# Multiplying x by layer 0's weights before the adjacency in a four-layer graph network kernel

**Profile.** One profiled execution on the slowest core, in us unless ns is written; L12 is line 12 of the kernel. 1 busy time (PEld: TensorE's weight loads), 2 busy tenths in 40 slices (PEclk: granted clock), 3 DMA queues, 4 the chain that ended last, 5 costly groups with the idle time before them and its releaser, 6 DMA issues.

```text
span 971.6 us, 8116 instructions
## 1 busy us (share of the span) xinstructions
PE 947.0 (97%) x2638; PEld 456.1 (47%) x2638; DVE 725.9 (75%) x1133; ACT 220.1 (23%) x807; POOL 177.9 (18%) x105
## 2 busy tenths in 40 slices
PE   4999999999999999999999999999999999999997
PEld 1344444444444545545454444444444444444455
DVE  3579788887777776677767777777777977777764
ACT  0447655465111111111101000000016111101111
POOL 2767887775000000000000000000012000000000
PEclk9999999999999999999999999999999999999999
DMA  9999999999999989898798999999977899999900
GB/s 265 332 310 350 354 346 308 296 283 299 332 311 312 278 262 298 249 284 257 264 294 261 306 304 295 313 302 324 287 253 172 276 319 315 326 298 284 308 17 22
DMA packets 157946, 273.71 MB, mean 282 GB/s; under 512 B 6192, under 2 KB 38992, under 8 KB 157904
## 3 DMA queue, kind: packets, MB, share of 16 engines
q1 hardware_dynamic: 80992, 137.34, 47.1%
q10 hardware_dynamic: 76512, 135.31, 44.9%
q0 software_dynamic: 400, 0.54, 0.2%
HBM read 271.07 MB, written 2.10 MB: 281 GB/s over the span
## 4 chain that ended last, share of the span: by engine, by line
PE 90%; DMA 4%; ACTq 3%; ACT 1%; issue 1%; POOL 1%; DVE 1%
PE agg L1033 82%; DMA raw<-in_adj 4%; PE agg L980 2%; PE y L1098 2%; ACTq L267 2%; ACTq L292 1%; ACT projected L437 1%; PE agg L989 1%; PE y_own L1114 1%; PE y L1096 1%; PE y_own L1067 1%; POOL projected L384 0%; PE rows_turned L1106 0%; PE own_turned L1056 0%; PE sums L1079 0%
## 5 line engine op out<-in xcount | busy, mean ns | idle before, releaser
L729 DVE STREAM_TRANSPOSE turned<-raw 128x1024 f32<-128x1024 f32 x496 | 605.0, 1234 | 201.3 <-PE agg L1033 160.9
L1033 PE MATMUL agg<-turned,odd 128*128 128x512 f32 x960 | 419.6, 593 | 1.7 <-ACT odd L547 1.7
L1033 PEld LDWEIGHTS agg<-turned,odd 128*128 128x128 f32 x960 | 179.5, 191 | 210.7 <-issue 205.2
L1033 PE MATMUL agg<-turned,even 128*128 128x512 f32 x512 | 227.0, 601 | 6.9 <-DMA even<-in_x 4.9
L1033 PE MATMUL agg<-turned,projected 128*128 128x512 f32 x512 | 220.6, 593 | 0.0
L384 POOL TENSOR_TENSOR projected<-raw 128x1024 f32<-128x1024 f32 x64 | 149.1, 2363 | 65.4 <-DMA raw<-in_adj 47.9
L1033 PEld LDWEIGHTS agg<-turned,even 128*128 128x128 f32 x512 | 97.0, 193 | 124.9 <-issue 107.9
L1033 PEld LDWEIGHTS agg<-turned,projected 128*128 128x128 f32 x512 | 97.3, 191 | 120.3 <-issue 119.8
L437 ACT ACTIVATE projected<-projected 128x256 f32<-128x256 f32 x256 | 102.6, 403 | 45.1 <-POOL projected L384 38.2
L425 POOL TENSOR_TENSOR even<-even,normed_t 128x512 f32<-128x512 f32 x7 | 8.8, 1265 | 496.2 <-ACT normed_t L534 496.2
L478 ACT ACTIVATE std<-mean_var,eps 128x4 f32<-128x4 f32 x30 | 9.0, 299 | 192.8 <-DVE mean_var L793 192.7
(11 more groups left out here) (142 smaller groups left out, 330.5 us busy)
## 6 DMA issues: line engine op xcount, KB each, us to landing
raw<-in_adj SPq DMA_DIRECT2D x112, 1024.0 KB, 14.4
raw<-in_adj ACTq DMA_DIRECT2D x112, 1024.0 KB, 16.0
raw<-in_adj SPq DMA_DIRECT2D x32, 256.0 KB, 9.8
raw<-in_adj ACTq DMA_DIRECT2D x32, 256.0 KB, 10.8
raw<-in_adj SPq DMA_DIRECT2D x16, 512.0 KB, 14.5
raw<-in_adj ACTq DMA_DIRECT2D x16, 512.0 KB, 16.0
out<-even SPq DMA_DIRECT2D x28, 64.0 KB, 14.2
even<-in_x SPq DMA_DIRECT2D x8, 128.0 KB, 10.5
```

The lines of the kernel that those rows point to most:

```text
L729: done = nc.vector.transpose(turned[:, p % TURNED_RING].rearrange("p b (g r) -> p g b r", g=GROUPS), squares)
L1033: last = nc.tensor.matmul(agg[:, k % 2, :], operand, turned[:, p % TURNED_RING, b, :], start=n == 0 and b == 0, stop=n == PAIRS - 1 and b ...
```

**Old kernel.**

| | us |
|---|---|
| median of three runs | 974.73 (974.39 to 975.7) |
| the profiled execution, time | 973.4 |
| the profiled execution, span | 971.6 |
| TensorE (PE) busy | 947.0 (97% of the span) |
| VectorE (DVE) busy | 725.9 (75%) |
| ScalarE (ACT) busy | 220.1 (23%) |
| GpSimd (POOL) busy | 177.9 (18%) |

**Computes.**

```python
def _L0_gnn_ref(x, adj, kernel, bias, beta):
    inv_deg = 1.0 / (jnp.sum(adj, axis=1) + beta)
    agg = adj @ x + beta[:, None] * x
    return inv_deg[:, None] * agg @ kernel + bias
def _L1_gnn_ref(x, adj, W, b):
    h_cat = jnp.concatenate([x, adj @ x], axis=-1)
    return jnp.maximum(jnp.einsum('nd,od->no', h_cat, W) + b, 0.0)
def _L2_gnn_ref(x, A, W, b, gamma, beta):
    h = A @ (x @ W) + b
    mean, var = jnp.mean(h, axis=0), jnp.mean((h - jnp.mean(h, axis=0)) ** 2, axis=0)
    h = gamma * (h - mean) * jax.lax.rsqrt(var + 1e-5) + beta
    return jnp.where(h >= 0, h, 0.2 * h)
def _L3_gnn_ref(h, adj, W_self, W_neigh):
    deg = jnp.clip(jnp.sum(adj, axis=1, keepdims=True), 1.0)
    return h @ W_self + (adj @ h / deg) @ W_neigh

x = _layernorm(x + _L0_gnn_ref(x, adj, ...))
x = _layernorm(x + _L1_gnn_ref(x, adj, ...))
x = _layernorm(x + _L2_gnn_ref(x, adj, ...))
x = _layernorm(x + _L3_gnn_ref(x, adj, ...))
```

**Modification.** x is multiplied by layer 0's weights first, so that the adjacency is multiplied by the products. For that, x is handled in eight sets of four blocks: each is transposed on TensorE (`flip_set`), copied by VectorE, multiplied by the weights (`project_set`) and copied back over x. Two quarters of x (four sets) are loaded ahead of the first slab and handled before its first product; the other two are loaded behind the first slab and handled between its products, where VectorE does its copies after all turns of that slab (`keep_sets`). TensorE also runs three products that nothing reads when the first part of the first slab has landed (`keep_busy_ahead`). A chunk's sums in layer 0 are then only transposed in `weights`. As x is overwritten, GpSimd's queue loads each chunk of it a second time for the residual (`load_residual`). The degrees of a chunk take one product over both slabs' row sums, and VectorE adds the two results. At the barrier the chain from statistics to the first operand is cut in two, blocks 0 and 1 ahead of blocks 2 and 3.

```diff
...
 BETWEEN = 4
+AHEAD = 3
+X_QUARTERS = ((1, 0), (1, 1), (0, 0), (0, 1))
+X_SETS = 2 * len(X_QUARTERS)
+FIRST_SETS, LATER_SETS_AT = 4, 3
...
 LOOPS = 16 * SLABS
-FIRST_CONSTANTS, CONSTANTS = 16 * 2, 16 * 8
+FIRST_CONSTANTS, CONSTANTS = 16, 16 * 8
...
+        def x_set(g):
+            a, h = X_QUARTERS[g // 2]
+            first = BLOCK_SET * (BLOCK_SET * a + 2 * h + g % 2)
+            return a, h, slice(first, first + BLOCK_SET)
+        def set_of(at):
+            a, b = at // (BLOCK_SET * BLOCK_SET), at % BLOCK_SET
+            return 2 * X_QUARTERS.index((a, b // 2)) + b % 2
+        def set_bank(g):
+            return (y_own, own_turned)[g % 2][:, :]
+        def set_rows(g):
+            return (agg_t, own_t)[g % 2]
+        def set_product(g):
+            return (y[:, :], agg[:, 1, :])[g % 2]
+        def residual_of(c):
+            return (biased, own_rows)[c % 2]
...
                             load_part(engine, i, q, h, groups)
-                    if k == 0:
-                        load_x(engine, slab_part(k, t), h, quadrants)
...
+            for a, h in X_QUARTERS[:FIRST_SETS // 2]:
+                load_x(sp, a, h, (0, 1))
...
                 load_slab(sp, i, (0, 1))
+                if i == 0:
+                    for a, h in X_QUARTERS[FIRST_SETS // 2:]:
+                        load_x(sp, a, h, (0, 1))
...
+            def load_residual(c):
+                if c >= 2:
+                    pool.wait_ge(y_read, c - 1)
+                a, s = divmod(c, BLOCK_SET)
+                for q in range(QUADRANTS):
+                    pool.dma_start(residual_of(c)[lanes(q), :, :], x_by_chunk[a, s, q]).then_inc(residual_loaded, 16)
             def make_biased(c):
+                pool.wait_ge(residual_loaded, LOAD * (c + 1))
                 if c == 0:
-                    for a in range(SLABS):
-                        for h in range(2):
-                            pool.wait_ge(x_loaded[a][h], LOAD)
                     pool.wait_ge(first_constants_loaded, FIRST_CONSTANTS)
-                else:
-                    pool.wait_ge(y_read, c)
-                nc.gpsimd.tensor_tensor(biased[:, :, :], even[:, x_chunk(c), :],
+                nc.gpsimd.tensor_tensor(residual_of(c)[:, :, :], residual_of(c)[:, :, :],
...
                     act.wait_ge(inverse_ready, 2 * c)
+                of_slabs = sums[:, 0:SLABS * GROUPS].rearrange("p (t g) -> p t g", t=SLABS)
                 for q in range(QUADRANTS):
-                    done = nc.scalar.activation(row_degrees[lanes(q)],
-                                                sums[lanes(q), BLOCK_SET * q:BLOCK_SET * (q + 1)], ACT.Copy)
+                    done = nc.scalar.activation(slab_degrees[lanes(q)],
+                                                of_slabs[lanes(q), :, BLOCK_SET * q:BLOCK_SET * (q + 1)], ACT.Copy)
...
+            def keep_turned(g):
+                dve.wait_ge(set_flipped, g + 1)
+                if g >= 2:
+                    dve.wait_ge(set_projected, g - 1)
+                nc.vector.tensor_copy(set_rows(g)[:, :], set_bank(g)).then_inc(set_turned, 1)
+            def keep_sets(first, last):
+                for g in range(first, last + 1):
+                    if g < last:
+                        keep_turned(g)
+                    if g > first:
+                        keep_projected(g - 1)
+            def keep_projected(g):
+                dve.wait_ge(set_projected, g + 1)
+                _, _, blocks = x_set(g)
+                nc.vector.tensor_copy(even[:, blocks, :].rearrange("p b d -> p (b d)"), set_product(g)).then_inc(x_projected, 1)
...
                 dve.wait_ge(degree_copied, c + 1)
+                step(nc.vector.tensor_reduce(row_degrees, slab_degrees.rearrange("p t b -> p b t"), AXIS.X, ALU.add))
...
                         dve.wait_ge(own_rows_copied, c + 1)
-                    add = biased if layer == DEGREE else own_rows
+                    add = residual_of(c) if layer == DEGREE else own_rows
...
             def variances_first():
...
                         last = row_statistics(0, b)
-                step(last)
-                for b in range(BLOCK_SET):
-                    last = nc.vector.bn_aggr(mean_var[:, 0, b, :], stats[:, 0, b, :])
-                last.then_inc(first_var, 1)
-            def factors_first():
-                dve.wait_ge(first_std, 1)
-                row_factors(0, self_rstd[:, 0:BLOCK_SET], slice(0, BLOCK_SET), first_norm, following=1)
+                    step(last)
+                    if h == 0:
+                        for b in range(2):
+                            last = nc.vector.bn_aggr(mean_var[:, 0, b, :], stats[:, 0, b, :])
+                        last.then_inc(first_var, 1)
+            def factors_first(h):
+                dve.wait_ge(first_std, h + 1)
+                row_factors(0, self_rstd[:, two(h)], two(h), first_norm, following=h)
...
                     turn(layer, c, n)
+                    if layer == DEGREE and c == 0 and n == SLAB_PAIRS - 1:
+                        keep_sets(FIRST_SETS, X_SETS)
...
+            keep_sets(0, FIRST_SETS)
...
             variances_first()
-            factors_first()
+            factors_first(0)
+            factors_first(1)
             for m in range(1, CHUNKS):
+                if m == 2:
+                    dve.wait_ge(rows_flipped, m)
+                    statistics(BATCHNORM, m)
...
                     turn(SAGE, 0, TURNED_RING + m - 3)
-                factors(BATCHNORM, m, m + 1 if m + 1 < CHUNKS else None)
+                factors(BATCHNORM, m, m + 1 if 1 < m < CHUNKS - 1 else None)
...
                 if layer == DEGREE:
-                    pe.wait_ge(x_loaded[m // BLOCK_SET][at % BLOCK_SET // 2], LOAD)
+                    pe.wait_ge(x_projected, set_of(at) + 1)
...
-            def place_loops():
+            def place_ident():
...
                 nc.tensor.transpose(rows_turned[:, 0, 0:P], ident[:, :], ident[:, :]).then_inc(ident_placed, 1)
+            def place_loops():
...
                 nc.tensor.transpose(sums[:, 0:BLOCKS], loops_raw, ident[0:BLOCKS, 0:BLOCKS]).then_inc(loops_turned, 1)
+            def flip_set(g):
+                a, h, blocks = x_set(g)
+                pe.wait_ge(x_loaded[a][h], LOAD)
+                if g >= 2:
+                    pe.wait_ge(set_turned, g - 1)
+                for b in range(BLOCK_SET):
+                    last = nc.tensor.transpose(set_bank(g)[:, columns(b)], even[:, blocks.start + b, :], ident[:, :])
+                last.then_inc(set_flipped, 1)
+            def project_set(g):
+                pe.wait_ge(set_turned, g + 1)
+                if g >= 2:
+                    pe.wait_ge(x_projected, g - 1)
+                else:
+                    pe.wait_ge(w0_loaded, 16)
+                for b in range(BLOCK_SET):
+                    last = nc.tensor.matmul(set_product(g)[:, columns(b)], set_rows(g)[:, columns(b)], w0[:, :],
+                                            start=True, stop=True)
+                last.then_inc(set_projected, 1)
+            def keep_busy_ahead():
+                pe.wait_ge(x_projected, FIRST_SETS)
+                pe.wait_ge(early_loaded, LOAD)
+                for _ in range(AHEAD):
+                    last = nc.tensor.matmul(y_own[:, :], ident[:, :], even[:, x_set(0)[2], :].rearrange("p b d -> p (b d)"),
+                                            start=True, stop=True)
+                last.then_inc(between_done, 1)
...
                     pe.wait_ge(degree_copied, c)
-                for t in range(SLABS):
-                    last = nc.tensor.matmul(sums[:, 0:GROUPS], fold[:, :, :].rearrange("p u j -> p (u j)"),
-                                            row_parts[:, c % 2, t, :], start=t == 0, stop=t == SLABS - 1)
-                last.then_inc(degree_done, 1)
+                nc.tensor.matmul(sums[:, 0:SLABS * GROUPS], fold[:, :, :].rearrange("p u j -> p (u j)"),
+                                 row_parts[:, c % 2, :, :].rearrange("p t g -> p (t g)"), start=True, stop=True,
+                                 ).then_inc(degree_done, 1)
...
                     pe.wait_ge(y_read, n - 1)
-                else:
-                    pe.wait_ge(first_constants_loaded, FIRST_CONSTANTS)
...
                         nc.tensor.matmul(y[:, columns(b)], own_t[:, columns(b)], w1_t[:, 0, :], start=True, stop=False)
-                    by = (w0[:, :], w1_t[:, 1, :], None, w3_neighbour[:, :])[layer]
+                    if layer == DEGREE:
+                        last = nc.tensor.transpose(y[:, columns(b)], agg_t[:, columns(b)], ident[:, :])
+                        continue
+                    by = w1_t[:, 1, :] if layer == CONCAT else w3_neighbour[:, :]
...
                     multiply(layer, c, n)
+                    g = FIRST_SETS + n - LATER_SETS_AT
+                    if layer == DEGREE and c == 0 and FIRST_SETS <= g <= X_SETS:
+                        if g < X_SETS:
+                            flip_set(g)
```

(68 more changed lines are left out.)

**Predicted.** The prediction took TensorE, busy 97% of the span, as the bound. Its terms, 7.5 - 1.1 - 3.8 - 2.0 - 1.0, gave -0.4 us, about -0.7 with an earlier first product: 974.0 us, range 970.3 to 977.3.

**Outcome.** About level: a run takes 0.34% more time than it did.

The changed kernel takes 978.31 us (median; 975.74 to 981.5) against 975.34 us of the kernel before, run beside it: the ratio is 1.0034, 95% interval 1.0024 to 1.0043, some 3.3 us slower. The profiled execution has 977.77 us and a span of 976.0 us, against 973.4 and 971.6, so the two traces are 4.4 us apart. Of the changed kernel's fifteen executions, five with a mean granted clock of 0.999 took 975.74 to 977.83 us, the profiled one among them, and ten with 0.997 or 0.998 took 978.23 to 981.5 us.

The account below looks back on a forecast made before the run.

Parts of the forecast that it names:

- the extra 0.52 MB of x and one turn: Before the first adjacency product: 1.8 us more landing plus a 1.25 us turn, so it starts near 17.9 instead of 15.10.
- VectorE's order: Before slab 1: VectorE keeps the last set before turning the slab, so TensorE waits 0.6 + 1.25 + 0.6, 2.5 us.
- Chunk 0 after its first product: Layer 0's chunk 0: 27.5 us of products, 6.7 for four sets at 1.67 each, and 2.5 of waiting.
- chunk 0 ends: End of layer 0's chunk 0: near 54.6 us instead of 47.05, 7.5 later.
- Waits that vanish in the next chunks: After chunk 0: 1.1 us of later waits for transfers vanish.
- Transposed sums and halved degree products: Layer 0's eight chunks: sums transposed instead of multiplied, -3.8 us; half of the degree products gone, -2.0 us.
- The barrier: At the barrier: the 1.7 us wait loses about 1.0, as only two blocks' statistics precede the first normalization.
- The second load of x for the residuals: Layer 0's residuals: the extra 2.1 MB of x is expected to be hidden by the later start.
- the forecast's -0.4 and -0.7: Whole kernel: the terms sum to -0.4 us; a somewhat earlier first product makes it about -0.7.
- The strongest way to slower: Before slab 0: TensorE idles after its early work and starts slowly again, about 3 us, giving 977.2 us; slower overall: 0.22.

**Why the prediction was wrong.**

**The main cause.** The forecast was 974.0 us, no change that shows; measured were 978.31 us, ratio to before 1.0034 (1.0024 to 1.0043). The change multiplies x by layer 0's weights before anything else, and so it puts the landing of those 64 KB ahead of the first adjacency product. They were issued at 3.61 us by GpSimd's queue, behind the first parts of x and slab 0, and took 11.3 us. TensorE waited 8.29 us for them, and VectorE, whose first turn stands behind its copies of the sets, with it; the first product started at 25.06 us, 9.96 us later than before. With this one transfer moved ahead of x on SyncE's queue it started at 17.91 us and the kernel took 973.02 us, ratio to before 0.9994 (0.9977 to 1.001). With it first on GpSimd's queue, issued at 1.25 us, it landed after 4.4 us and the kernel took 973.13 us. That the transfer's delay cost the time is shown by both; why it took 11.3 us is not.

**The step that failed.** The prediction counted the extra 0.52 MB of x and one turn, and let the first product start near 17.9 us (its terms, 15.10 + 1.8 + 1.25, give 18.15). With the weights moved it started at 17.91 us: the transfers of x and slab 0 were sized rightly. The step that failed is that nothing else was put ahead of the first product, so that the weights' transfer stood at nothing where it cost 7.15 us of start. The prediction left out that in the kernel before the weights are needed only behind chunk 0, and in the changed one at 7 us. The profile before had a warning: TensorE waits 5.9 us there for the loops (layer 0's `beta`, 8 KB each), issued at 1.3 us on GpSimd's queue and landed after 7.6 us. A small transfer on that queue behind the first parts of a slab had been slow; the prediction didn't ask whether one had come onto the path.

**A second, smaller miss.** The prediction put VectorE's order at its 2.5 us of waiting and counted no loss of rate behind it. In the trace of the changed kernel there is none. But ten of its fifteen executions, with a mean granted clock of 0.997 or 0.998, took 978.23 to 981.5 us, and the five with 0.999, the traced one among them, 975.74 to 977.83. A difference of 0.002 over 976 us is 2.0 us of full rate, about what a fall of the clock behind this wait cost where a trace shows it (1.7 us, below). That the ten have their loss at this place is not shown.

**The other terms, in the traces.**
- Chunk 0 after its first product: 36.7 us were forecast. It takes about 35.5 (25.06 to 46.87 + 32 x 0.43 = 60.6 us). A set in it costs 0.43 + 0.89 = 1.3 us instead of 1.67; VectorE's order costs 2.58 us of waiting, where 2.5 were forecast.
- In all, chunk 0 ends 13.8 us later (60.6 against 39.92 + 16 x 0.43 = 46.8 us), instead of 7.5.
- Waits that vanish in the next chunks: 1.1 us forecast; 3.1 us is what is left of the 13.8 at the end of chunk 0, less the 9.37 us at chunk 2's sums and the 2 x 0.67 us of savings on the way. Rows of the kernel before show 1.8 of them: stalls at 47.60 and 78.03 us (1.1), and two waits for ScalarE's copies of the sums (0.7), all gone. The other 1.3 us no row shows as a wait.
- Transposed sums and halved degree products: 5.8 us forecast, 5.4 measured, 0.45 + 0.22 us in each of eight chunks: over the five from chunk 2's sums to chunk 7's, the lag fell from 9.37 to 5.99 us.
- The barrier: 1.0 us forecast, 0.83 measured (5.31 less 4.48); the wait there fell from 1.70 to 0.88 us.
- The second load of x for the residuals was expected to be hidden, and costs nothing that shows: no adjacency product of layer 0 waits after 46.87 us in the changed kernel.

The sum is then 13.8 - 3.1 - 5.4 - 0.8 = +4.5 us, and the traces differ by 4.4; this checks little, since the 3.1 is itself a remainder. Every term but the start was within some 2 us. With the weights moved the spans are 971.0 us against 971.6, and -0.6 lies between the forecast's -0.4 and -0.7, but that is in part luck: chunk 0 ended some 9.1 us later there and not 7.5 (40.14 + 10.12 + 13 x 0.43 = 55.9 against 46.8), and about as much more than forecast was won back in the next chunks.

**The strongest way to slower** named in the prediction was another one: TensorE idle between its early work and slab 0, then starting slowly, about 3 us. That mechanism is real (1.7 us at that place) but was not the cause. In the changed kernel the delayed sets and three products that nothing reads run up to the first adjacency product, which goes at full rate. With the weights moved and those three products left out, the granted clock was 0.72 from 18 to 24 us and 16 instructions took 8.83 us instead of 7.13; the kernel's time, 973.79 us, is not resolved from the 973.02 with them.

**Why 7.15 us at the start became 5.0 at the end.** With the weights moved alone, the granted clock fell to 0.77, 0.50 and 0.88 in the three stretches of 2 us behind the 2.58 us wait for VectorE, and the 19 instructions there took 1.9 us more than at full rate. Turning slab 1's first pair ahead of the last copies took away wait and fall: 971.06 us, ratio to before 0.9968 (0.9954 to 0.9983). That kernel reached the sums of chunk 0 4.2 us sooner than with the weights moved alone, 0.8 of it by an earlier landing of slab 0, and ended 2.1 us sooner. Of the rest, 1.31 us is a wait for VectorE's turn at 109.74 us, and that turn had itself waited 2.54 us for its slab: there the transfers set the pace, and what is won at the start is in part waited away. No run tested how far.

**What to carry to other kernels.**

When a change moves work to the front, list every transfer that this work needs, with its queue and the time of its issue, and size each by the rows of the kernel's first microseconds: on GpSimd's queue, 64 KB took 4.4 us when issued ahead of slab 0 and 11.3 us behind its first parts. A small constant that gates the first product belongs ahead of the bulk in issue order; here that gave back 5.0 us of the 976.0 us span. And a wait of a few microseconds on the matrix engine may cost more than its length, when the rate falls behind it: 1.9 us here behind a wait of 2.58.

**What the runs showed of the hardware.**

The same 64 KB on the same GpSimd queue took 4.4 us when issued at 1.25 us, 11.3 us when issued at 3.61 us, and 5.8 us when issued at 30.33 us beside running slabs (in the kernel before). The loops, 8 KB each, show the same order: 7.6 us when issued at 1.3 us behind a slab that went out from 0.73 us, and 3.7 us at 1.29 us when the slab went out from 2.63. So the transfers on this queue were slow behind the first parts of a slab; what made the 11.3 us so long beside the other loaded time, 5.8, was not isolated. The Trainium skill, in "DMA: Bandwidth & Descriptors", section "Anatomy of one DMA — SWDGE (gpsimd) path", gives a fit for such a transfer of 2.0 us plus its bytes over 436 GB/s, 2.15 us here as an estimate. The three times on this path, 4.4, 5.8 and 11.3 us, are all above it, so for this kernel's start the measured times decide. The 2.4 us on SyncE's queue, ahead of all else, are near it, but that is another path.

The granted clock fell behind a wait of 2.58 us in three kernels with the weights moved, and did not in the profiled execution of the changed kernel over a wait of the same length, with nearly the same work ahead of it. So a wait of this size sometimes costs the rate and sometimes not. The Trainium skill, in "TensorE: Matmul & The Clock Gate", section "HAM oscillation — how this bites in real kernels", tells of falls to the lower level behind waits for transfers. The rows of 0.77, 0.50 and 0.88 agree that the clock falls behind a wait; that a wait for VectorE of 2.58 us is enough, though not in every execution, is what these runs add.
